# Another order of the attention steps: the first value run moved behind the scores, one step of lag more

### What is the reference?

```python
x = x + 0.5 * _L0_ffn_ref(_layernorm(x), ...)
x = x + _L0_attn_ref(_layernorm(x), ...)
x = x + 0.5 * _L0_ffn_ref(_layernorm(x), ...)
...
# attention: t = 2048, h = 16, dq = 64, nb = 10, maxlen = 128
d = jnp.arange(t)[:, None] - jnp.arange(t)[None, :]
valid = (d >= 0) & (d < maxlen)
bias = jnp.where(valid, 0.0, NEG).astype(jnp.float32)
D_ntT = jnp.where(valid[None, :, :], b_nd[:, jnp.clip(d, 0, maxlen - 1)], 0.0)
extra = jnp.einsum('bhtn,ntp->bhtp', R, D_ntT)
logits = jnp.einsum('bhtd,bhpd->bhtp', Q, K) / math.sqrt(dq) + bias + extra
W = jax.nn.softmax(logits, axis=-1)
A = jnp.einsum('bhtp,bhpd->bhtd', W, V)
...
return A @ Wproj + bproj
```

### Which lines change?

The first value run is made of step s-3 instead of s-2, behind the scores; both value runs of one step now stand in the same step, with the transpositions of s-2 and the band product between them. VectorE copies the transpositions after the logits, and ScalarE copies the value result and the band product after its exponentials. The value projections use four banks in place of three, and their order over steps is 1-3, 4-6, 7. Two projections of the output move by one step, and the first part of one routing round is divided in two (`route_max`, which holds what followed the copy to `lg`; not shown).

```diff
@@ -45,7 +45,8 @@
 NQK = 16
 NV = 8
 V_SIDE = (0, 1, 1, 0, 0, 1, 1, 0)
-LAG = 2
+
+PT_LAG, LAG = 2, 3
 
 SCORE_BANKS = 3
 
...
@@ -95,7 +96,7 @@
 
 
 def z_steps(g):
-    return (6, 12, 15) if g < NGROUP - 1 else (6, 11, 15)
+    return 7, 11, 15
 
 
 def stats_step(g):
...
@@ -128,10 +129,6 @@
     if s == place_step(g) and g >= 2:
         extra.append(("p", g))
     return extra
-
-
-def late(g, s):
-    return s < 2 or (s >= 1 and bool(step_uses(g, s - 1)))
 
 
 USES = [("p", 0), ("p", 1), ("w", 0), ("b", 0), ("w", 1), ("b", 1), ("bias",), ("w", 2), ("b", 2), ("w", 3), ("b", 3), ("t", 0)]
...
@@ -210,7 +207,7 @@
         bank += [av_banks[:, i, :] for i in range(2)]
         bank += [ctx.enter_context(nc.psum_tensor(f"bank{i}", [P, 512], F32)) for i in range(5, 8)]
         acc, misc, ptb = bank[4], bank[5], bank[6:8]
-        v_bank = [bank[6], bank[7], acc]
+        v_bank = [bank[6], bank[7], acc, bank[3]]
 
         w_all = sb("w_all", [P, E, WS], F32R)
         w_flat = w_all[:, :, :].rearrange("p e c -> p (e c)")
...
@@ -843,7 +840,7 @@
                 if j == 0 and g:
                     act.wait_ge(v_carried, g)
                 c = 512 * (j % 2)
-                nc.scalar.activation(vt[:, 1 + j // 2, c:c + 512], v_bank[j % 3][:, :], ACT.Copy).then_inc(v_done[0], 1)
+                nc.scalar.activation(vt[:, 1 + j // 2, c:c + 512], v_bank[j % 4][:, :], ACT.Copy).then_inc(v_done[0], 1)
 
             def qkv(g):
                 if g == 0:
...
@@ -878,24 +875,11 @@
                         x_hi(g + 1)
                     if s == turn_step(g) + 1 and g >= 1:
                         x_route(3 + g)
+                    if s == 0:
+                        nc.scalar.activation(warm[:, :], epst[:, 0:1], ACT.Exp)
+                        v_out(g, 0)
                     if s < NQ:
-                        if s == 0:
-                            nc.scalar.activation(warm[:, :], epst[:, 0:1], ACT.Exp)
-                            e_out(g, 4)
-                            v_out(g, 0)
-                        if s > LAG:
-                            av_out(g, s - LAG - 1)
-                        if s + 4 < NQ and not late(g, s):
-                            e_out(g, s + 4)
-                        if s - T_STEP in (2, 3) and g + 1 < NGROUP:
-                            half = s - T_STEP - 2
-                            normalise(f"t{g + 1}", range(2 * half, 2 * half + 2))
-                        if s - stats_step(g) in (2, 3) and g >= 1:
-                            half = s - stats_step(g) - 2
-                            normalise(f"x{3 + g}", range(2 * half, 2 * half + 2))
                         for i in range(4):
-                            if (s, i) in ((0, 2), (1, 1), (1, 3)):
-                                v_out(g, 3 if s == 0 else 4 if i == 1 else 7)
                             n = 4 * s + i
                             if i % 2 == 0 and (n >= 8 or g):
                                 act.wait_ge(pn_ready, g * NP + n // 2 - 3)
...
@@ -903,20 +887,26 @@
                             nc.scalar.activation(ex_s[n // 2 % 4][:, WIN * (i % 2):WIN * (i % 2) + WIN], lg_s[n % 8],
                                                  ACT.Exp, bias=nmx[:, n:n + 1], scale=-1.0,
                                                  accum_out=sums[:, n:n + 1]).then_inc(p_ready, 1)
-                            if (s == 1 and i == 1) or (s >= 2 and s + 4 < NQ and late(g, s) and i == 0):
-                                e_out(g, s + 4)
+                    if s == NQ and g + 1 < NGROUP:
+                        qk_out(g + 1, 0)
+                    if s == NQ + 2 and g + 1 < NGROUP:
+                        qk_out(g + 1, 5)
+                    if s >= LAG:
+                        av_out(g, s - LAG)
+                    if s < 3:
+                        v_out(g, (3, 4, 7)[s])
+                    if s + 4 < NQ:
+                        e_out(g, s + 4)
                     if s == logits_step(g) + 1 and g >= 1:
                         route_exp(1 + g)
-                    if s >= NQ:
-                        av_out(g, s - LAG - 1)
-                    if s == NQ and g + 1 < NGROUP:
-                        qk_out(g + 1, 0)
-                        qk_out(g + 1, 1)
-                if g + 1 < NGROUP:
-                    qk_out(g + 1, 4)
-                av_out(g, NQ - 1)
-                if g + 1 < NGROUP:
-                    qk_out(g + 1, 5)
+                    if s - T_STEP in (2, 3) and g + 1 < NGROUP:
+                        half = s - T_STEP - 2
+                        normalise(f"t{g + 1}", range(2 * half, 2 * half + 2))
+                    if s - stats_step(g) in (2, 3) and g >= 1:
+                        half = s - stats_step(g) - 2
+                        normalise(f"x{3 + g}", range(2 * half, 2 * half + 2))
+                    if s in (NQ, NQ + 1) and g + 1 < NGROUP:
+                        qk_out(g + 1, 1 if s == NQ else 4)
 
             normalise("x0")
             x_route(0)
...
@@ -1018,7 +1008,12 @@
                     use = USE["r", j + 2]
                     dve.wait_ge(misc_full, use + 1)
                     v.tensor_copy(lg_, misc[:, 0:nb * E].rearrange("p (t e) -> p t e", t=nb)).then_inc(misc_done, 1)
-                    dve.wait_ge(misc_done, use + 1)
+
+            def route_max(j):
+                f, _, nb = ROUNDS[j]
+                lg_, dl_, _, _, _, _, _, mx_ = route_bufs(j)[0:8]
+                if f == 1:
+                    dve.wait_ge(misc_done, USE["r", j + 2] + 1)
                     v.memset(gate[:, 3:4], 0.0).then_inc(rt_link, 1)
                 dve.wait_ge(rt_link, j * RT + 1)
                 v.tensor_reduce(mx_, lg_, X, ALU.max).then_inc(rt_link, 1)
...
@@ -1264,7 +1259,7 @@
                 if j == 1 and g:
                     dve.wait_ge(v_carried, g)
                 c = 512 * (j % 2)
-                v.tensor_copy(vt[:, 1 + j // 2, c:c + 512], v_bank[j % 3][:, :]).then_inc(v_done[1], 1)
+                v.tensor_copy(vt[:, 1 + j // 2, c:c + 512], v_bank[j % 4][:, :]).then_inc(v_done[1], 1)
 
             def pt_out(g, p):
                 if p >= 4:
...
@@ -1278,13 +1273,9 @@
 
             def attention(g):
                 for s in range(NQ + LAG):
-                    for k in range(2):
-                        if s >= LAG:
-                            pt_out(g, 2 * (s - LAG) + k)
-                        if 1 <= s <= NQ:
-                            recip(g, 2 * (s - 1) + k)
-                    if s == X_STEP + 1 and g + 1 < NGROUP:
-                        x_lo(g + 1)
+                    if 1 <= s <= NQ:
+                        recip(g, 2 * s - 2)
+                        recip(g, 2 * s - 1)
                     if s - 1 in z_steps(g):
                         z_add(g, z_steps(g).index(s - 1))
                     if s == logits_step(g) + 1 and g >= 1:
...
@@ -1303,23 +1294,29 @@
                                                    in1=wide[:, s % 4, WIN * BAND_OF[i]:WIN * BAND_OF[i] + WIN],
                                                    scale=-1.0, scalar=3.0e38, op0=ALU.add, op1=ALU.min,
                                                    accum_out=nmx[:, n:n + 1]).then_inc(l_ready, 1)
-                        if s < 2:
-                            v_out(g, (1, 5)[s])
-                        if s < 2:
-                            v_out(g, (2, 6)[s])
-                        if s in COMBINE_STEPS and g + 1 < NGROUP:
-                            combine(0, 4 * g + 4 + COMBINE_STEPS.index(s))
-                        if s == T_STEP and g + 1 < NGROUP:
-                            dve.wait_ge(comb, 4 * g + 8)
-                            stats(f"t{g + 1}")
-                        if s == stats_step(g) and g >= 1:
-                            dve.wait_ge(z_added, g)
-                            stats(f"x{3 + g}")
+                    if s < 2:
+                        v_out(g, (1, 5)[s])
+                        v_out(g, (2, 6)[s])
+                    if s == NQ + 1 and g + 1 < NGROUP:
+                        qk_out(g + 1, 2)
+                    if PT_LAG <= s < NQ + PT_LAG:
+                        pt_out(g, 2 * (s - PT_LAG))
+                        pt_out(g, 2 * (s - PT_LAG) + 1)
+                    if s == X_STEP + 1 and g + 1 < NGROUP:
+                        x_lo(g + 1)
+                    if s == logits_step(g) + 1 and g >= 1:
+                        route_max(1 + g)
+                    if s in COMBINE_STEPS and g + 1 < NGROUP:
+                        combine(0, 4 * g + 4 + COMBINE_STEPS.index(s))
+                    if s == T_STEP and g + 1 < NGROUP:
+                        dve.wait_ge(comb, 4 * g + 8)
+                        stats(f"t{g + 1}")
+                    if s == stats_step(g) and g >= 1:
+                        dve.wait_ge(z_added, g)
+                        stats(f"x{3 + g}")
                     if g >= 1 and 0 < s - logits_step(g) < 4:
                         first = (4, 7, 10, RT + 1)
```

(60 more changed lines are left out.)

### What did one profiled run look like?

The page is one execution under the profiler, slowest core; times in us unless marked ns, Lnnn a source line. Parts: engine busy times, 40 slices in busy tenths (PEclk is TensorE's granted clock), DMA queues, the critical chain, the costliest instruction groups (busy, mean ns, idle before and its releaser), DMA issues.

```text
span 582.3 us, 16151 instructions
## 1 busy us (share of the span) xinstructions
PE 497.6 (85%) x5286; PEld 390.6 (67%) x5286; DVE 414.8 (71%) x1613; ACT 355.9 (61%) x1068; POOL 274.3 (47%) x350
## 2 busy tenths in 40 slices
PE   3768589998899999999799998899998779999960
PEld 3446478777667777667677676777677668788850
DVE  5868357984688754788945779874875867987962
ACT  5445257664578756688645888545877348566640
POOL 7465606411067650477530676410778433126725
PEclk9959879998999999999999999999999989999995
DMA  8553356313578703786305777106777103234532
GB/s 276 214 176 101 107 158 185 88 51 109 154 185 220 197 12 79 186 217 175 101 10 141 189 191 185 55 12 182 202 194 198 53 27 92 69 106 127 137 110 72
DMA packets 113778, 77.79 MB, mean 134 GB/s; under 512 B 9745, under 2 KB 110209, under 8 KB 113697
## 3 DMA queue, kind: packets, MB, share of 16 engines
q1 hardware_dynamic: 109600, 68.37, 41.7%
q0 software_dynamic: 4096, 8.40, 5.0%
HBM read 42.62 MB, written 34.11 MB: 132 GB/s over the span
## 4 chain that ended last, share of the span: by engine, by line
PE 48%; DVE 21%; issue 13%; POOL 8%; ACT 7%; DMA 3%; POOLq 0%; DVEq 0%; SPq 0%; ACTq 0%
PE bank L1724 6%; PE av_banks L1715 4%; POOL xs L578 4%; ACT work L903 4%; PE bank L1687 4%; DVE work L1301 3%; PE bank L1434 3%; DVE work L1273 3%; PE bank L1537 3%; PE bank L1552 3%; PE bank L1436 3%; PE bank L1435 3%; PE bank L1540 2%; PE bank L1538 2%; PE av_banks L1573 2%
## 5 line engine op out<-in xcount | busy, mean ns | idle before, releaser
L643 POOL TENSOR_TENSOR work<-work,rsum 128x384 f32<-128x384 f32 x128 | 103.6, 827 | 152.1 <-DVE rsum L1277 151.2
L903 ACT ACTIVATE work<-work,nmx 128x192 f32<-128x192 f32 x256 | 113.4, 445 | 27.4 <-DVE nmx L1301 23.0
L1273 DVE COPY work<-bank 128x384 f32<-128x384 f32 x128 | 69.1, 547 | 30.9 <-PE bank L1687 30.2
L603 POOL DMA_INDIRECT wide<-ys,idx x64 | 61.7, 964 | 54.9 <-PE bank L1540 22.0
L1301 DVE CUSTOM_DVE_ANT_0 work<-bank,wide 128x192 f32<-128x192 f32 x256 | 75.9, 353 | 15.3 <-issue 13.1
L1715 PEld LDWEIGHTS av_banks<-work,vt 64*64 64x64 f32 x2048 | 55.7, 132 | 45.9 <-DVE work L1273 23.4
L1715 PE MATMUL av_banks<-work,vt 64*64 64x128 f32 (+1 forms) x2048 | 71.9, 255 | 14.4 <-DVE work L1273 10.1
L1687 PE MATMUL bank<-ident,work 128*128 128x128 f32 x384 | 59.2, 282 | 6.4 <-POOL work L643 4.7
L785 ACT ACTIVATE work<-bank 128x256 f32<-128x256 f32 x99 | 38.0, 384 | 34.1 <-PE bank L1540 29.1
L1143 DVE TENSOR_TENSOR work<-bank,work 128x256 f32<-128x256 f32 x99 | 41.3, 417 | 22.4 <-ACT work L785 20.7
L1678 PE MATMUL bank<-kt,qt 64*64 64x192 f32 x1024 | 53.9, 325 | 0.9 <-DVE qt L1220 0.9
(11 more groups left out here) (244 smaller groups left out, 1186.1 us busy)
## 6 DMA issues: line engine op xcount, KB each, us to landing
wide<-skew SPq DMA_DIRECT2D x64, 384.0 KB, 4.2
skew<-es SPq DMA_DIRECT2D x128, 128.0 KB
es<-xs SPq DMA_DIRECT2D x47, 128.0 KB
ys<-work SPq DMA_DIRECT2D x47, 128.0 KB
xs<-work SPq DMA_DIRECT2D x1, 1984.0 KB, 7.4
xs<-work SPq DMA_DIRECT2D x2, 960.0 KB, 6.4
skew<-kt SPq DMA_DIRECT2D x4, 384.0 KB, 2.7
x<-in_L_attn_X SPq DMA_DIRECT2D x4, 256.0 KB, 4.1
```

The costliest lines, as they stand in the source:

```text
L603: nc.gpsimd.indirect_dma_start(out=dst, out_offset=None, in_=ys[SEGS[r][2]], in_offset=bass.IndirectOffsetOnAxis(ap=idx[:, k, b:b + 1], ax ...
L643: nc.gpsimd.tensor_tensor(pn_s[p % 4].rearrange("p (h c) -> p h c", h=2), ex_s[p % 4].rearrange("p (h c) -> p h c", h=2), ri, ALU.mult).th ...
L903: nc.scalar.activation(ex_s[n // 2 % 4][:, WIN * (i % 2):WIN * (i % 2) + WIN], lg_s[n % 8], ACT.Exp, bias=nmx[:, n:n + 1], scale=-1.0, acc ...
L1273: v.tensor_copy(pt_s[p % 4], ptb[p % 2][:, 0:2 * WIN]).then_inc(pt_done, 1)
```

### How fast was the old version?

| | before |
|---|---|
| median of 3 runs | 587.04 us (586.32 to 587.45) |
| profiled execution | 583.99 us, span 582.3 us |
| TensorE (PE) busy | 497.6 us, 85% |
| VectorE (DVE) busy | 414.8 us, 71% |
| ScalarE (ACT) busy | 355.9 us, 61% |
| GpSimd (POOL) busy | 274.3 us, 47% |
| granted TensorE clock, mean | 0.954 |
| copy of a value result, ScalarE, L872 | 0.383 us (median of 64) |
| copy of a band product, ScalarE, L823 | 0.588 us (mean of 60) |
| band product on the chain, L1594 | 0.24 us |
| wait of the transpositions (L1687) for copies of the value projection, 158 to 466 us | 1.5 us in all |

### Faster or slower?

Change in run time: +2.7%.

The changed kernel takes 602.23 us (median of 10 runs, 598.84 to 607.31) against 586.51 us in the same number of runs of the kernel before: slower by 2.67%, ratio 1.0267 with a 95% interval of 1.0229 to 1.0305. The profiled execution has a span of 599.8 us, 17.5 us more than the one before (582.3 us).

What follows compares the result with a forecast made beforehand. The prediction took TensorE to set the time in the attention stage. Its terms, 8 + 2 + 1 - 3 - 0.5, gave 7.5 us less, 579.5 us, range 569 to 589 us.

Steps and rivals of the forecast that it cites:

- the copy of the band product: On ScalarE in attention: a 0.59 us band copy, counted in a load of some 2.8 us a step.
- ScalarE's lateness: In plain attention steps ScalarE's value copy comes 0.25 us short; steps with projection or other work hide it.
- The waits for VectorE and GpSimd: TensorE in attention: 8 of 10.1 us for transposition copies and 2 of 4.7 us for normalised weights come back.
- the third step of lag: In attention it gives VectorE's copy of the transpositions a whole step; 8 of 10.1 us expected back.
- The wait for the value result: First value run waits for ScalarE's copy: 0.25 us short in perhaps 16 of 64 steps, 3 us more than now.
- its strongest counter-case: Value copy behind exponentials stalls TensorE 0.4 us in nearly all 48 projection-free steps: about 595 us; chance of slower 0.15.
- The fourth bank for the value projection: In the value projection it takes 1 of the 1.5 us of waits for its copies.
- The longer drain: At each group's end the drain is one step longer, but qk products fill three of four: 0.5 us lost.

### Why was the prediction wrong?

The forecast was 579.5 us, 7.5 us faster, within 569 to 589 us; measured were 602.23 us, 15.7 us slower.

**The main cause.** The band product (made four steps ahead of its use), the output projections, the router's products and the transposition of the next group share one PSUM bank. The change lets ScalarE empty that bank of a band product only behind four exponentials and a value copy, while TensorE makes the band product late in its step, one value run ahead of the projection that needs the bank. TensorE waits 19.3 us for that copy (13.1 us before projections, 6.2 us before two kinds of router products), where it waited 2.2 us before, and behind the four longest of these waits the granted clock falls. With the band product held back behind the second product, and nothing else undone, the waits are 3.2 us, 2.2 us of them the old ones, and the kernel takes 585.27 us, the same as before (ratio 0.9983, 0.9952 to 1.0014). With only the copy moved two exponentials earlier, in the steps that have a second product in the bank, it takes 588.51 us. And the kernel before, with nothing but this copy put behind its exponentials in such steps, takes 615.23 us.

**The step that failed.** The sum priced the copy of the band product only as 0.59 us of ScalarE's load in a step, and said that steps with a projection or other work hide ScalarE's lateness. It is the other way round: those are the steps that pay. A copy out of a shared bank has two dates, the one at which its data is needed (four steps later, harmless) and the one at which the bank is needed again (0.56 us of value run later). The prediction named neither; the second is the term that its sum left at nothing. The diff showed it: in the kernel before ScalarE emptied the bank at the head of its step, and in the step after one with a second user of the bank the band product was made and copied later (`late`, which the change removes); and the second projection of the first three groups stood at step 12, where no band product stands before it. Moving it back there in the changed kernel gave 595.79 us.

The same step failed a second time, on VectorE. Its copy of the next group's transposed rows out of the same bank moved behind the logits and the copies of transpositions, and a product of the routing in the third group waits 2.15 us for it; before there was no such wait. This wait stands, with 1.6 to 2.6 us, in all runs of the new order, also in the one that takes 585.27 us. What it costs was not tried.

**The waits for VectorE and GpSimd.** Forecast were 10 of 14.8 us back. All 14.8 us went: the third step of lag does what it was argued to do, and plain steps in the middle of a group are shorter (2.6 against 3.3 us for one of them).

**The wait for the value result.** It was forecast to grow by 3 us from 3.6 us and grew by 8.1, to 11.7 us in 24 cases. The mechanism was right, the size was not: 24 steps and not 16 have it, with about 0.5 us and not 0.25 us each. The 3 us were not worked out either: 16 times 0.25 us is 4 us, which is 0.4 us and not 3 us above the 3.6 us of before. But this wait is not what made the kernel slower: it was 12.2 and 11.1 us in the two runs that took 588.51 and 585.27 us. Copying the value result ahead of the fourth exponential nearly halved it, to 6.5 us, and the time was 607.49 us; the waits for the band copy were longer there (23.3 us), so that run does not price it. The way to 595 us that the prediction named as its strongest counter-case ran over this wait, so it had the right direction and engine and the wrong bank; that its number lies near 602.23 us is luck. With the bank freed of the late band copy, the new order gains nothing: 11.1 us of this wait are left, beside 3.2 us for the band copy, 2.2 us for VectorE's copy out of the shared bank and 2.0 us of the scores for VectorE, 18.5 us, in the place of 10.1 + 4.7 + 3.6 + 2.2 = 20.6 us before. From the first scores to those of the fourth group TensorE was idle for 1.9 us less than before and busy for 2.4 us more; the clock that fell behind the 2.2 us wait can account for 1.7 us of that. Which of these would have to go for a net gain was not tried.

**Values and drain.** The fourth bank for the value projection was to bring 1 us of 1.5; the value run's wait for those copies after the change is again 1.5 us. The longer drain was put at 0.5 us. From the scores of the last step to the first scores of the next group it takes 29.1 to 29.5 us against 27.0 to 27.7, about 2 us more in each of three groups, while the second step of each group takes 3.3 us against 5.9. This is work moved and not added: eight value runs and three steps' transpositions now follow the last scores, where six and two did.

**The clock.** It was 1.00 throughout attention before, and the sum took every price at that level. After the change sixteen matmuls of a projection took 3.68 instead of 2.05 us at a granted clock of 0.53. The Trainium skill, in "TensorE: Matmul & The Clock Gate", section "HAM oscillation — how this bites in real kernels", describes bursts of matmuls of which each starts at the lower clock after a wait. In its example the waits are for DMA, of 3 to 5 us. The trace agrees in part: here the waits are for a copy by ScalarE, and the clock fell behind four of the 15, of 1.66 to 1.85 us, and not behind the eleven shorter ones.

**The balance.** Of the 17.5 us between the two profiled spans 16.9 us lie between the first scores of the first group and those of the fourth: 13.2 us in which TensorE was idle longer, and 3.7 us in which it was busy longer with the same number of products. The waits of TensorE that name a releaser grew by 12.9 us, from 23.8 to 36.7 us over attention, which fits the first part; the sum of length times (1 - clock), 6.8 us, is an upper bound for what the clock cost. How much each wait brought about stays open, and a separate bank for the projections was not tried.

### What carries over to other kernels?

When an order is changed, go through each buffer that two producers share and ask for every copy out of it not when its data is needed but which instruction claims the buffer next, and what the copying engine does before it gets there. Each engine here works in the order of its program and passes on the delay of everything in front of the copy: four exponentials and a value copy, about 2.1 us, cost waits of up to 1.85 us each here, and four logits and two copies of transpositions on VectorE one of 2.15 us. The steps with extra work on the engine that bounds the kernel hide nothing if that work itself claims the delayed buffer.

### What did the runs show of the hardware that was not expected?

A wait of 1.66 us, at the end of 4.8 us in which TensorE was busy for 2.75 us, was followed by a granted clock of 0.53 over the next 3.6 us, so that a 2.05 us group of matmuls took 3.68 us. The length of the wait did not decide it. The same wait of 2.15 us, for VectorE's copy in the third group, was followed by a granted clock of 0.52 (371 to 374 us) in the run with the band product held back, and by 1.00 in the changed kernel as it was:

```profile
389.00:392.00 3.00, 2.12 (x41) 2.07 (x41) 1.02 (x6) 0.68 (x3) 1.61 (x2) 1.00 0.00 0
392.00:395.00 3.00, 2.23 (x40) 1.86 (x33) 2.87 (x15) 2.13 (x9) 0.00 (x0) 1.00 0.02 5
```

What else decides it, no run here shows.
